# Flamingo layer in fp32 on eight cores: batch 0's values placed by TensorE and a mask, and exponentials of batches 0 and 1 taken wide after a subtraction on VectorE

**Trace summary.** The page is one execution under the profiler, slowest core; times in us unless marked ns, Lnnn a source line. Parts: engine busy times, 40 slices in busy tenths (PEclk is TensorE's granted clock), DMA queues, the critical chain, the costliest instruction groups (busy, mean ns, idle before and its releaser), DMA issues.

```text
span 170.9 us, 3450 instructions; the slowest of 8 cores (169.3 to 170.9 us)
## 1 busy us (share of the span) xinstructions
PE 157.6 (92%) x1114; PEld 142.2 (83%) x1114; DVE 101.3 (59%) x295; ACT 103.5 (61%) x344; POOL 98.1 (57%) x121
## 2 busy tenths in 40 slices
PE   7696988896999998989989999999899999999993
PEld 7574977785999998979978899879888888998892
DVE  2197466679866684465685375767275429541753
ACT  3349678998998489964989499713712245121510
POOL 8567081488999989956774318708810185813200
PEclk9999699999999999999999999999999999999999
DMA  6781129990007000004301000000603500000003
GB/s 124 214 257 26 33 44 248 289 331 19 0 2 244 8 2 0 4 2 144 107 2 61 0 4 0 0 4 4 211 35 94 215 6 0 0 0 4 0 0 123
DMA packets 5809, 12.22 MB, mean 72 GB/s; under 512 B 832, under 2 KB 2976, under 8 KB 5280
## 3 DMA queue, kind: packets, MB, share of 16 engines
q1 hardware_dynamic: 5792, 12.01, 23.4%
HBM read 10.54 MB, written 1.08 MB: 68 GB/s over the span
## 4 chain that ended last, share of the span: by engine, by line
PE 44%; ACT 20%; POOL 13%; issue 9%; DVE 6%; SPq 5%; DMA 1%; DVEq 0%; ACTq 0%; POOLq 0%
ACT pr L700 9%; PE ps_s L570 8%; PE ps_gu L570 8%; SPq L286 5%; PE ps_d L559 3%; POOL wd L1172 3%; PE ps_gu L537 3%; PE ps_c L467 3%; POOL vbd L1123 2%; PE ps_a L604 2%; PE ps_b L604 2%; PE ps_d L604 2%; ACT vn_room L674 2%; PE ps_c L604 2%; POOL wu L1172 2%
## 5 line engine op out<-in xcount | busy, mean ns | idle before, releaser
L700 ACT ACTIVATE pr<-ps_s,mx 128x77 f32<-128x77 f32 x128 | 35.4, 341 | 6.8 <-DVE mx L880 6.6
L1161 POOL TENSOR_TENSOR pr<-pr,ffn_whole 128x256 f32<-128x256 f32 x16 | 13.2, 853 | 21.2 <-DMA ffn_whole<-coef_scratch 11.5
L1133 POOL TENSOR_TENSOR kbd<-kt,consts 128x616 fp32r<-128x616 f32 x16 | 20.9, 1319 | 7.3 <-PE ps_s L411 4.9
L1167 POOL TENSOR_TENSOR h<-hf,h 128x256 fp32r<-128x256 f32 x20 | 14.7, 736 | 11.2 <-ACT h L771 11.1
L880 DVE TENSOR_REDUCE mx<-ps_s 128x4 f32<-128x308 f32 x32 | 14.9, 471 | 10.3 <-PE ps_s L411 10.2
L537 PE MATMUL ps_gu<-x2T,wg 128*128 128x256 f32 x120 | 18.9, 293 | 0.0
L411 PE MATMUL ps_s<-kbd,qs 128*128 128x308 f32 x64 | 16.6, 351 | 2.2 <-ACT pr L700 1.1
L1150 POOL TENSOR_TENSOR hf<-hf,ffn_whole 128x256 f32<-128x256 f32 x16 | 11.9, 746 | 9.9 <-DVE hf L1005 9.9
L537 PE MATMUL ps_gu<-x2T,wu 128*128 128x256 f32 x120 | 17.5, 281 | 0.0
L559 PE MATMUL ps_d<-wd,h 128*128 128x256 f32 x120 | 17.0, 286 | 0.0
L537 PEld LDWEIGHTS ps_gu<-x2T,wg 128*128 128x128 f32 x120 | 16.0, 189 | 0.2
(11 more groups left out here) (156 smaller groups left out, 375.8 us busy)
## 6 DMA issues: line engine op xcount, KB each, us to landing
ffn_whole<-coef_scratch SPq DMA_DIRECT2D x4, 1024.0 KB, 5.7
ffn_whole<-in_wg SPq DMA_DIRECT2D x2, 640.0 KB, 8.2
ffn_whole<-in_wu SPq DMA_DIRECT2D x2, 640.0 KB, 8.5
ffn_whole<-in_wd SPq DMA_DIRECT2D x2, 640.0 KB, 10.4
x<-in_x SPq DMA_DIRECT2D x4, 256.0 KB, 6.9
out<-x SPq DMA_DIRECT2D x2, 256.0 KB, 2.0
out<-x SPq DMA_DIRECT2D x4, 128.0 KB, 1.9
early<-in_wk SPq DMA_DIRECT2D x2, 128.0 KB, 4.3
```

Source lines behind the costliest of these rows:

```text
L700: last = nc.scalar.activation(pr[:, t, m, at:at + LK], ps_s[:, s % 2, j * LK:(j + 1) * LK], ACT.Exp, bias=mx[:, s, j:j + 1], accum_out=total)
L1133: G.tensor_tensor(kbd[:, :, g].rearrange("p n (j k) -> p n j k", j=HG), kt[:, b, :, g].unsqueeze(2).broadcast_to([P, 2, HG, LK]), key_mask ...
L1161: last = G.tensor_tensor(v[:, n], v[:, n], coef_rows[order[n]][:, m], ALU.mult)
L1167: G.tensor_tensor(h2[:, n_ch % HBUF, 1], hf[:, n_ch % HBUF], f32(h2[:, n_ch % HBUF, 0]), ALU.subtract).then_inc(f_hlo, 1)
```

**Old kernel.**

- median of 3 runs: 171.82 us (171.79 to 172.59)
- profiled execution: 172.65 us, span of its slowest core 170.9 us
- spans of the eight cores: 169.3 to 170.9 us
- granted clock of the cores: 0.99 to 1.0

**Task.**

```python
# x (32, 256, 256), ctx_512 (32, 77, 128); q = layernorm(x), k = v = ctx_512; 16 heads of 16 columns
scores = jnp.einsum('bhqd,bhkd->bhqk', qh, kh) * scale
attn = jax.nn.softmax(scores, axis=-1)
out = jnp.einsum('bhqk,bhkd->bhqd', attn, vh)
x = x + jnp.tanh(g_xattn[0]) * (concat @ Wo + bo)
...
# FFN on layernorm(x): router softmax, top 2 of 8 experts as coef
gate = jnp.einsum('th,ehd->etd', x_flat, experts_gate)
up = jnp.einsum('th,ehd->etd', x_flat, experts_up)
expert_out = jnp.einsum('etd,edh->eth', jax.nn.silu(gate) * up, experts_down)
routed = jnp.einsum('eth,te->th', expert_out, coef)
x = x + jnp.tanh(g_ffn[0]) * (routed + shared_out)
```

**Modification.** Batch 0's values no longer go through `vn` and the DMAs. ScalarE repeats batch 0's context eight times side by side (`context8`, in the room of `hf`), TensorE multiplies each piece of 128 of these rows with the value weights of the heads that fall into it (`placed`), and VectorE multiplies the result with a 0/1 mask into `vbd` (`placed_out`); GpSimd writes the ones. Values of batches 1 to 3 still go by the twelve DMAs, now in three groups between weight pieces 3, 4 and 5, so pieces 0 to 2 are asked for ahead of all of them, and x of batches 2 and 3 comes last. The clearing of `vbd` is cut in five, three of them ahead of batch 0's inverse deviation. In batches 0 and 1 VectorE subtracts the maxima from the scores into `pr` (`shifted`, 308 columns), and ScalarE takes one exponential of 616 columns in place (`wide_exps`) for two steps; the score banks are free after the subtraction. `x2h` and `oT` of batch 0 lie in `hf`. The queues of all five engines are reordered; GpSimd splits piece 1 earlier.

```diff
-        vn_room = sb("vn_room", [P, HPM * KD * B * VC])
-        vn = vn_room[0:CROW].rearrange("k (j m b c) -> k j m b c", j=HPM, m=KD, b=B)
-        x2h = vn_room[:, 0:TPB * D].rearrange("p (t d) -> p t d", t=TPB)
-        oT = vn_room[:, TPB * D:TPB * D + KD * S].rearrange("p (m s) -> p m s", m=KD)
-        vbd = sb("vbd", [P, NB, HPM, KD, B, VC])
+        vn_room = sb("vn_room", [P, 2 * TPB * D])
+        vn = vn_room[0:CROW, 0:HPM * (B - 1) * KD * VC].rearrange("k (j b m c) -> k j b m c", j=HPM, b=B - 1, m=KD)
+        vbd = sb("vbd", [P, NB, HPM, B, KD, VC])
...
+        context8 = hf[:].rearrange("p n s -> p (n s)")[:, 0:GW]
+
+        def x2h(b):
+            rows = hf[:, 0:TPB].rearrange("p n s -> p (n s)") if b == 0 else vn_room[:, 0:TPB * D]
+            return rows.rearrange("p (t d) -> p t d", t=TPB)
+
+        def oT(b):
+            rows = hf[:, 0:KD].rearrange("p n s -> p (n s)") if b == 0 else vn_room[:, TPB * D:TPB * D + KD * S]
+            return rows.rearrange("p (m s) -> p m s", m=KD)
+
...
+        def heads_of(i):
+
+            return i * P // LK, min((i + 1) * P - 1, GW - 1) // LK + 1
+
+        def placed_cols(i):
+            widths = [(heads_of(n)[1] - heads_of(n)[0]) * KD * DK for n in range(i + 1)]
+            return slice(sum(widths[:-1]), sum(widths))
+
+        def value_cols(b):
+
+            return ps_b[0:CROW, 0:D] if b == 1 else ps_c[0:CROW, (b - 2) * D:(b - 1) * D]
...
+        def scores_free(b, s):
+
+            n = NSTEP * b + s - 1
+            return (a_sub, n) if n <= NSTEP * LATE else (a_exp, n - NSTEP * LATE)
+
...
+        SPREADS = (range(0, 3), range(3, 5), range(5, 8))
...
-            def spread_values():
-
-                sp.wait_ge(a_vn, 2)
-                sp.wait_ge(w_vzero, 1)
+            def spread_values(heads):
+
+                sp.wait_ge(a_vn, B - 1)
+                sp.wait_ge(w_vzero, NB)
                 sp.wait_ge(w_vones, 1)
-                for j in range(HPM):
+                for j in heads:
...
-                        sp.dma_start(vbd[at:at + rows, i, j].rearrange("p m b c -> p (m b c)"),
-                                     vn[k:k + rows, j].rearrange("p m b c -> p (m b c)")).then_inc(l_v, 16)
+                        sp.dma_start(vbd[at:at + rows, i, j, 1:B].rearrange("p b m c -> p (b m c)"),
+                                     vn[k:k + rows, j].rearrange("p b m c -> p (b m c)")).then_inc(l_v, 16)
...
-                if n == 1:
-                    spread_values()
-                if n == 3:
-                    for b in range(2, B):
-                        load_batch(b)
+                if n > 2:
+                    spread_values(SPREADS[n - 3])
                 sp.dma_start(whole(n), src).then_inc(l_ffn[n], 16)
+            for b in range(2, B):
+                load_batch(b)
...
-            def values(h):
-
-                pe.wait_ge(l_c[h], 16)
-                if h == 0:
+            def values(b):
+
+                pe.wait_ge(l_c[b // HB], 16)
+                if b == 1:
                     pe.wait_ge(l_wv, 16)
-                bank = ps_c if h else ps_b
-                for n in range(HB):
-                    last = mm(bank[0:CROW, n * D:(n + 1) * D], cT[:, h, n], wv, start=True, stop=True)
-                last.then_inc(a_v, 1)
+                mm(value_cols(b), cT[:, b // HB, b % HB], wv, start=True, stop=True).then_inc(a_v, 1)
+
+            def placed(i):
+
+                if i == 0:
+                    pe.wait_ge(a_c8, 1)
+                    pe.wait_ge(l_wv, 16)
+                rows, (first, end) = (P if i < NB - 1 else REST), heads_of(i)
+                mm(ps_d[0:rows, placed_cols(i)], context8[:, i * P:i * P + rows], wv[:, first * KD * DK:end * KD * DK],
+                   start=True, stop=True).then_inc(a_pv, 1)
...
-                    pe.wait_ge(a_exp, NSTEP * b + s - 1)
+                    pe.wait_ge(*scores_free(b, s))
...
-                pe.wait_ge(a_exp, NSTEP * b + 2 * KD * t + (2 if c == 0 else 4))
+                if b < LATE:
+                    pe.wait_ge(a_wide, TPB * KD * b + KD * t + (1 if c == 0 else KD))
+                else:
+                    pe.wait_ge(a_exp, NSTEP * (b - LATE) + 2 * KD * t + (2 if c == 0 else 4))
...
-                if t == 0:
+                if t == 0 and b == 0:
+                    pe.wait_ge(a_placed, NB)
+                    pe.wait_ge(a_pones, 1)
+                elif t == 0:
-                        last = mm(ps_c[:, m * VW:(m + 1) * VW], pT[0:rows, at, t], vbd[0:rows, i, :, m, b],
+                        last = mm(ps_c[:, m * VW:(m + 1) * VW], pT[0:rows, at, t], vbd[0:rows, i, :, b, m],
...
-            keep_warm(62); keys(0, 0); keys(0, 1); turn_x(0); keys(0, 2); keys(0, 3); queries(0); values(0)
-            values(1); scores(0, 0); scores(0, 1); keys(1, 0); bias_through_wo(); scores(0, 2); scores(0, 3)
-            turn_x(1); turn_p(0, 0, 0); keys(1, 1); scores(0, 4); turn_p(0, 0, 1); scores(0, 5); turn_p(0, 0, 2)
-            queries(1); scores(0, 6); scores(0, 7); attend(0, 0); scores(1, 0); turn_p(0, 1, 0); scores(1, 1)
-            turn_p(0, 1, 1); turn_p(0, 1, 2); attend(0, 1); keys(1, 2); scores(1, 2); turn_o(0); scores(1, 3)
-            out_proj(0); scores(1, 4); turn_p(1, 0, 0); scores(1, 5); turn_p(1, 0, 1); keys(1, 3); turn_p(1, 0, 2)
-            scores(1, 6); turn_p(1, 1, 0); scores(1, 7); turn_x2(0); attend(1, 0); route(0); gate_up(0, 0)
...
+            keep_warm(62); keys(0, 0); turn_x(0); keys(0, 1); keys(0, 2); keys(0, 3); queries(0); placed(0)
+            placed(1); keys(1, 0); values(1); scores(0, 0); scores(0, 1); keys(1, 1); values(2); placed(2)
+            values(3); placed(3); scores(0, 2); placed(4); scores(0, 3); turn_x(1); turn_p(0, 0, 0); scores(0, 4)
+            scores(0, 5); queries(1); turn_p(0, 0, 1); turn_p(0, 0, 2); scores(0, 6); scores(0, 7)
+            bias_through_wo(); attend(0, 0); turn_p(0, 1, 0); keys(1, 2); scores(1, 0); turn_p(0, 1, 1)
+            scores(1, 1); turn_p(0, 1, 2); attend(0, 1); scores(1, 2); scores(1, 3); turn_o(0); scores(1, 4)
+            out_proj(0); keys(1, 3); turn_p(1, 0, 0); scores(1, 5); turn_p(1, 0, 1); scores(1, 6); turn_p(1, 0, 2)
+            turn_p(1, 1, 0); scores(1, 7); turn_x2(0); attend(1, 0); route(0); gate_up(0, 0); gate_up(0, 1)
...
-            def values_out(h):
-                act.wait_ge(a_v, h + 1)
-                bank = ps_c if h else ps_b
-                nc.scalar.copy(vn[:, :, :, 2 * h:2 * h + 2, 0:DK].rearrange("k j m b d -> k (j m) b d"),
-                               bank[0:CROW].rearrange("k (b n d) -> k n b d", b=2, d=DK)).then_inc(a_vn, 1)
+            def context_repeated():
+                act.wait_ge(l_c[0], 16)
+                nc.scalar.copy(context8.rearrange("p (j k) -> p j k", j=HPM),
+                               cT[:, 0, 0, LEAD:LEAD + LK].unsqueeze(1).broadcast_to([P, HPM, LK])).then_inc(a_c8, 1)
+
+            def values_out(b):
+                act.wait_ge(a_v, b if b == 1 else B - 1)
+                nc.scalar.copy(vn[:, :, b - 1, :, 0:DK],
+                               value_cols(b).rearrange("k (j m d) -> k j m d", j=HPM, m=KD)).then_inc(a_vn, 1)
...
+            def wide_exps(b, t, m):
+
+                act.wait_ge(a_sub, NSTEP * b + 2 * KD * t + 2 * (m + 1))
+                nc.scalar.activation(pr[:, t, m], pr[:, t, m], ACT.Exp).then_inc(a_wide, 1)
...
-            norm(0); keys_hi(0, 0); gains_tanh(); keys_hi(0, 1); keys_hi(0, 2); keys_hi(0, 3); queries_hi(0, 0)
-            queries_hi(0, 1); values_out(0); queries_hi(0, 2); values_out(1); queries_hi(0, 3); exps(0, 0)
-            exps(0, 1); norm(1); exps(0, 2); exps(0, 3); probs_out(0, 0); exps(0, 4); exps(0, 5); queries_hi(1, 0)
-            exps(0, 6); queries_hi(1, 1); exps(0, 7); keys_hi(1, 0); probs_out(0, 1); weights_hi(0)
-            bias_gained_out(); queries_hi(1, 2); queries_hi(1, 3); exps(1, 0); weights_hi(1); exps(1, 1)
-            attended_out(0); wr_hi(); keys_hi(1, 1); exps(1, 2); exps(1, 3); keys_hi(1, 2); probs_out(1, 0)
...
+            norm(0); keys_hi(0, 0); keys_hi(0, 1); keys_hi(0, 2); keys_hi(0, 3); context_repeated()
+            queries_hi(0, 0); queries_hi(0, 1); queries_hi(0, 2); values_out(1); keys_hi(1, 0); queries_hi(0, 3)
+            norm(1); wide_exps(0, 0, 0); values_out(2); values_out(3); probs_out(0, 0); weights_hi(0)
+            wide_exps(0, 0, 1); weights_hi(1); wide_exps(0, 1, 0); queries_hi(1, 0); keys_hi(1, 1); gains_tanh()
+            queries_hi(1, 1); wide_exps(0, 1, 1); probs_out(0, 1); bias_gained_out(); queries_hi(1, 2)
+            queries_hi(1, 3); weights_hi(2); keys_hi(1, 2); wr_hi(); wide_exps(1, 0, 0); attended_out(0)
+            weights_hi(3); weights_hi(4); wide_exps(1, 0, 1); probs_out(1, 0); keys_hi(1, 3); wide_exps(1, 1, 0)
+            norm2(0); x2_hi(0); norm(2); route_exp(0); gate_tanh(0, 0); gate_tanh(0, 1); coefs_out(0)
...
+            def shifted(b, s):
+
+                t, m, h = s // (2 * KD), s // 2 % KD, s % 2
```

(104 more changed lines are left out.)

125 lines of the change are left out of this document (52 added, 73 removed).

**Forecast.** The prediction took TensorE as the limit over most of the kernel, with the first 50 us open; -0.9 - 1.3 + 0.7 + 0.5 = -1.0 us gave 170.8 us, range 168.6 to 172.9 us.

**After the run.** The edit saved 3.6% of the run time.

The changed kernel takes 165.78 us (median of 4 runs, 165.44 to 166.09) against 171.87 us before: ratio 0.9636, 95% interval 0.9603 to 0.967, so 6.1 us or 3.6% faster. The forecast was 170.8 us, between 168.6 and 172.9 us. In some executions further down, the cores of a die show a lower granted clock for most of the span and take longer; they are left out of the times given here, and where only such an execution was profiled, its cores of like clock are compared.

A forecast was written before the change was run, and what follows sets the result against it.

The forecast's parts named there:

- the change touches little after 50 us beyond the order of the queues: From 50 us on: TensorE is the limit, idle about 6 us in 121, and little changes there; no term in the sum.
- Earlier weights give nothing directly, since TensorE has no gap at 45 to 60 us: Weight pieces asked for and split earlier: no direct gain, as TensorE has no gap at 45 to 60 us.
- The start, -0.9 us: Batch 0's norm: with three of five clears ahead, clearing ends near 3.5 us, so norm and following chain come 0.9 us sooner.
- Waits for exponentials and placement, -1.3 us: Between 10 and 60 us: TensorE waits 1.1 us for exponentials and 0.7 us for DMA placement; 1.3 of 1.8 us won.
- 8 us a batch leave ScalarE: Batches 0 and 1: a wide exponential of about 0.7 us replaces eight narrow ones, 2.7 us, freeing some 8 us a batch.
- TensorE's own work, +0.7 us: Batch 0's values: five small placing matmuls and one value matmul less cost TensorE an estimated 0.7 us.
- VectorE's price, +0.5 us: 10 to 50 us: subtractions, 7.5 us, and maskings, 1.2 us, nearly fill VectorE; its later copies and maxima cost TensorE 0.5 us.

**Why the prediction was wrong.**

- **Outcome.** Forecast: 1.0 us faster. Measured: 6.1 us faster, 171.87 to 165.78 us. The direction was right, the size was not, and the time lies outside the range. Span of the slowest core by part: start -0.9 us forecast and +0.1 us measured, middle stretch (first scores to first expert matmul) -0.1 and -2.5 us, late stretch (from there to the end) nothing and -4.3 us.
- **The step that failed: "the change touches little after 50 us beyond the order of the queues".** The order of the queues after the first expert matmul is the largest single cause of the outcome. The late stretch fell from 125.5 to 125.7 us to 121.5 to 121.8 us, with the same 852 matmuls. With that late order alone behind the old first part the kernel took 169.35 us in the place of 171.97 us (ratio 0.9846). With the old late order behind the new first part it took 173.52 us, about 3.4 us of it from the splice itself, and the waits of before stood there again one for one (0.9 us for the norm of the FFN input, 0.8 us for a copy of probabilities, 0.6 us for the router's coefficients, 0.3 us for another copy). The prediction had read 6 us of TensorE idle time after 50 us and put none of it into its sum. About 3 us of it lie behind the last matmul and stayed; the other 2.7 us went, all of them.
- **What the order leaves.** With the late order alone the late stretch is still 1.4 us longer than in the changed kernel. Some 0.9 us of this are the weights: with the weight traffic and all splits put back, it was 122.4 to 122.6 us, and a wait of 0.6 us of an expert matmul for VectorE's product `hf` came back. "Earlier weights give nothing directly, since TensorE has no gap at 45 to 60 us" was true of that window, but the wait that they save comes 25 us after the first expert matmul. GpSimd had 69.8 us of work in the late stretch before and has 65.0 us now. The other 0.5 us aren't settled; with the traffic put back, weight piece 2 was still split earlier than with the old first part (done 0.5 us after the first expert matmul, not 2.1 us), so they may be weights too. That is not shown.
- **The start, -0.9 us: mechanism right, little of it kept.** With three of the five clears ahead of it in the place of one whole clear, GpSimd takes up the inverse deviation at 4.47 to 4.88 us where it was 5.42 us, and seven cores begin the transposes 0.5 to 0.9 us sooner. The slowest core of the profiled execution waited for the constants (8.13 us against 7.99 us before), so there the start is worth nothing. In the two quickest executions, with 163.7 and 163.8 us on their slowest cores, some 0.5 us may have been kept, an estimate from the middle and late stretches, which vary by 0.3 us at most. The term was taken to the end without asking what the next limit is, and whether every core has it.
- **Waits for exponentials and placement, -1.3 us: right in kind, placement priced too low.** Both waits are gone. The prediction took the placement at its wait, 0.7 us. But on the slowest core TensorE was late itself (see the clock below), which hid the rest of the wait: the last DMA landed at 24.62 us and the first product of probabilities and values began at 24.76 us, on the quickest cores at 23.19 us. Now it begins 9.73 us after the first scores in the place of 11.96 us, 2.2 us won on the slowest core and 0.7 us on core 5. That the placement counts is shown by putting it back to the DMAs as well: the product began at 24.8 to 25.8 us in the place of 21.5 to 22.1 us, on every core right behind the last landing.
- **Exponentials misread.** The prediction let 8 us a batch leave ScalarE, from eight narrow exponentials at 0.34 us each. They overlap: 64 of them had ScalarE busy for 15.4 us, 1.9 us for eight. The eight wide ones take 5.7 us, so 9.7 us left it for both batches and not 16 us. The sum doesn't use this figure, so the time doesn't suffer from it.
- **The clock, not in the sum.** On the slowest core of before, TensorE had two gaps (0.7 and 1.1 us) between 14.9 and 17.3 us, and its granted clock was 0.73 in the five microseconds from 15 us, a mix of its two levels, 2.4 and 1.2 GHz. Its work ahead of the first product ended at 24.10 us, where it was 22.86 us on core 5 with full clock. On the slowest core this cost nothing, since the placement landed later still; on core 2, where it had landed at 22.97 us, the product began at 23.92 us. Three of the eight cores had the dip; the others had the same gaps without it. In the changed kernel the clock was 1.00 on all cores between 10 and 50 us. The Trainium skill ("TensorE: Matmul & The Clock Gate", Part 1) says that the default state is throttled and that activity releases it; the three dips behind gaps fit this, and the five cores without one show that these gaps don't always bring it.
- **TensorE's own work, +0.7 us: right in kind, a little low.** On core 5 TensorE was busy 1.05 us longer in the middle stretch (25.92 to 26.97 us), and its idle time there fell by 2.0 us.
- **VectorE's price, +0.5 us: sizes right, effect wrong.** The sixteen subtractions took 7.4 us (forecast 7.5), a wide exponential 0.716 us (forecast 0.7), five maskings 1.1 us (forecast 1.2), and VectorE was busy 35.8 of the 40 us from 10 to 50 us. The middle stretch still became 1.0 us shorter on a core with full clock: TensorE's waits for VectorE there fell from 3.0 us to about 0.9 us, with a new order of VectorE's queue, and the prediction had not counted these waits. With the wide exponentials alone in the old orders the kernel took 176.99 us, because TensorE waited 3.1 us and 2.5 us for VectorE; with the new orders and narrow exponentials it took 182.07 us, because TensorE waited 10.1 us for ScalarE. Against before, the first loses 5.0 us and the second 10.1 us; together they gain. The prediction added the terms as if they were independent.
- **A page that bears on the exponentials.** The Trainium skill ("ScalarE: Activation LUTs", What ACT_TABLE_LOAD costs) gives an activation with a per-partition bias 280 ns and 0.833 ns an element, and one with immediates 186 ns and the same per element; by these a narrow one is an estimated 344 ns and a wide one 699 ns. The traces agree, with 336 and 716 ns.

**What to carry to other kernels.**

When a change comes with new queues for in-order engines, price the order as a term of its own: list the limiting engine's idle rows over the whole span, and ask of each whether its releaser could stand earlier, not only of those next to the edit. Moving work from one engine to another and the order that fits it are one change; here either alone cost more than both bring. The size of a wait is not the price of its cause: compare when the cause ends on each core. A gain at the start counts only if the slowest core has it. And a test that puts a queue back can break another wait: read who releases the longest wait before blaming the edit that was meant.

**What the runs showed that was not expected.**

The spread between cores went with the placement DMAs: the middle stretch, which differed by 1.6 us between cores before, differs by 0.02 us now that TensorE doesn't wait for a DMA in it and no core has a dip of the clock. The constants' load, one of 95.5 KB where it was 75.5 KB, had landed by 5.3 us on core 5 and at 8.0 us on core 4 in one execution. The larger size isn't needed for that: with the wide exponentials alone, where the load has its old 75.5 KB, it landed by 5.3 us on one core and at 8.1 us on another. What makes it late on one core was not tried.
